# Attention scores from two fp32r parts on two row tiles, in place of three bf16 parts on one

### What is the reference?

```python
x = x + xattn(layernorm(x), ctx, ctx, Wq, Wk, Wv, Wo)   # the part that changes
x = x + mamba2(layernorm(x), ...)
x = x + experts(layernorm(x), ...)

def xattn(query, key, value, Wq, Wk, Wv, Wo):
    q = heads(query @ Wq, 32)                 # 32 heads of 16
    k = repeat(heads(key @ Wk, 8), 4)
    v = repeat(heads(value @ Wv, 8), 4)
    scores = einsum('bhqd,bhkd->bhqk', q, k) * 16 ** -0.5
    probs = softmax(scores)                   # over 2048 keys
    return merge(einsum('bhqk,bhkd->bhqd', probs, v)) @ Wo
```

### Which lines change?

Keys and queries are split in two fp32r parts. Three pairs (high-high, low-high, high-low) take 48 rows, and with the two rows of the maxima 50. Even key blocks of 128 lie with their stack on partitions 0 to 49, odd ones on partitions 64 to 113, so that even and odd blocks use different row tiles of the TensorE array; the queries are on both. A row pair takes one matmul in each tile; columns alternate between the tiles. The maxima come to the first tile by ScalarE as before, and GpSimd copies them to the second; GpSimd also zeroes them in a slot before `rows` reads it. The three split steps after the high part fall to one, the stacking takes 10 DMAs per head instead of 12, and the first `columns` of head 0 stand before the last block of the value projection's copy and between the rows of head 1.

```diff
-PAIRS = [(0, 0), (0, 1), (0, 2), (1, 0), (1, 1), (2, 0)]
-KROWS = HD * len(PAIRS)
+EVEN = SK // 2
+HALF = EVEN + QCOLS
+K_PART, Q_PART = (0, 1, 0), (0, 0, 1)
+ROWS_AT = (0, HD, 2 * HD + 2)
+TROWS = 3 * HD + 2
+TB = 64
+MAT, MROWS = 32, 2
-KQ_LOADS = 12 * 16
+KQ_LOADS = 10 * 16
...
+            def stack(i, tile, n, cols, part, done):
+                at = EVEN * tile
+                sp.dma_start(kq[TB * tile + ROWS_AT[n]:TB * tile + ROWS_AT[n] + HD, i % SLOTS,
+                                cols.start - at:cols.stop - at].bitcast(F32),
+                             parts[HD * i:HD * i + HD, part, cols].bitcast(F32)).then_inc(done, 16)
...
+            def maxima_to_odd(i):
+                s = i % SLOTS
+                pool.wait_ge(vslot_ready, min(KVH, SLOTS + max(0, i - 1)))
+                if i:
+                    pool.wait_ge(m_cleared, 2 * min(i, KVH - 2))
+                pool.wait_ge(m_copied, i + 1)
+                pool.tensor_copy(kq[mb, s, 0:QCOLS], kq[ma, s, EVEN:HALF]).then_inc(m_spread, 1)
+            def clear_maxima(i, s):
+                if i:
+                    pool.wait_ge(scores, NKB * i)
+                pool.wait_ge(m_spread, i + 1)
+                pool.memset(kqf[ma, s, EVEN:HALF], 0.0).then_inc(m_cleared, 1)
+                pool.wait_ge(m_cleared, 2 * i + 1)
+                pool.memset(kqf[mb, s, 0:QCOLS], 0.0).then_inc(m_cleared, 1)
+            for i in range(KVH):
+                maxima_to_odd(i)
+                if i + 2 < KVH:
+                    clear_maxima(i, (i + 2) % SLOTS)
+                if i and i + 2 < KVH:
+                    pool.wait_ge(m_cleared, 2 * i + 2)
+                    pool.wait_ge(pv_groups, 4 * i)
+                    v_slot(i + 2, (i + 2) % SLOTS)
...
             for n in range(5):
                 act.wait_ge(qk_psum, n + 1)
-                act.activation(parts[:, 0, chunks[n][0]], ps[:, chunks[n][1], :], ACT.Copy).then_inc(part1, 1)
-                second_part(n)
+                act.activation(part_of(0, chunks[n][0]), projected(*chunks[n]), ACT.Copy).then_inc(part1, 1)
...
-                dve.tensor_tensor(resid[:, chunks[n][0]], ps[:, chunks[n][1], :], parts[:, 0, chunks[n][0]],
-                                  ALU.subtract).then_inc(residual, 1)
-                third_part(n)
+                dve.tensor_tensor(part_of(1, chunks[n][0]), projected(*chunks[n]), part_of(0, chunks[n][0]),
+                                  ALU.subtract).then_inc(part2, 1)
...
-                for j in range(2):
-                    at = 1024 * half + 512 * j
-                    last = pe.matmul(ps[:, 2 * (c % 2) + j, :], kq[0:KROWS, s, KCOLS + P * r:KCOLS + P * r + P],
-                                     kq[0:KROWS, s, at:at + 512], start=True, stop=True)
+                pe.matmul(ps[:, 2 * (c % 2), :], kq[0:TROWS, s, EVEN + P * r:EVEN + P * r + P],
+                          kq[0:TROWS, s, 512 * half:512 * half + 512], start=True, stop=True)
+                last = pe.matmul(ps[:, 2 * (c % 2) + 1, :], kq[TB:TB + TROWS, s, P * r:P * r + P],
+                                 kq[TB:TB + TROWS, s, QCOLS + 512 * half:QCOLS + 512 * half + 512],
+                                 start=True, stop=True)
...
                 if b == 0:
                     pe.wait_ge(m_copied, i + 1)
+                elif b == 1:
+                    pe.wait_ge(m_spread, i + 1)
...
-                pe.matmul(ps[:, score_bank(s, b), :], kq[0:KROWS + MROWS, s, P * b:P * b + P],
-                          kq[0:KROWS + MROWS, s, KCOLS:], start=True, stop=True).then_inc(scores, 1)
+                half = P * (b // 2)
+                if b % 2:
+                    keys = kq[TB:TB + TROWS, s, QCOLS + half:QCOLS + half + P]
+                    queries = kq[TB:TB + TROWS, s, 0:QCOLS]
+                else:
+                    keys = kq[0:TROWS, s, half:half + P]
+                    queries = kq[0:TROWS, s, EVEN:HALF]
+                pe.matmul(ps[:, score_bank(s, b), :], keys, queries, start=True, stop=True).then_inc(scores, 1)
...
                     pe.wait_ge(ld_kq[(s + 2) % SLOTS], turns)
+                    pe.wait_ge(m_cleared, i * 2 + 2)
                     rows(i + 2, (s + 2) % SLOTS, 0)
...
             rows(1, 1, 0)
+            pe.wait_ge(ident_set, 1)
+            maxima_to_rows(0, SLOTS - 1)
+            project_v(3, 3)
+            pe.wait_ge(v_copied, 3)
+            columns(0, 0, 0, first=True)
             rows(1, 1, 1)
+            pe.wait_ge(v_copied, 4)
+            columns(0, 0, 1, first=True)
+            columns(0, 0, 2, first=True)
             rows(1, 1, 2)
-            pe.wait_ge(ident_set, 1)
-            pe.wait_ge(v_copied, 4)
-            maxima_to_rows(0, SLOTS - 1)
-            head_start(0, 0, first=True)
+            columns(0, 0, 3, first=True)
+            rows(1, 1, 3)
```

More of the change, by code:

```diff
@@ L40 @@
 SLOTS = 3
-PAIRS = [(0, 0), (0, 1), (0, 2), (1, 0), (1, 1), (2, 0)]
-KROWS = HD * len(PAIRS)
-MROWS = 2
+EVEN = SK // 2
+HALF = EVEN + QCOLS
+PART = SK + QCOLS
+K_PART, Q_PART = (0, 1, 0), (0, 0, 1)
[3 more added lines that the diff above has]
+MAT, MROWS = 32, 2
 WARM = 9
-KQ_LOADS = 12 * 16
+KQ_LOADS = 10 * 16
 KQ_EARLY = 12 * 16
@@ L133, in build @@
         wsel = small[:, 80:88]
-        B = sb("arena_b", [P, 12288])
+        with ExitStack() as early:
+            kqp = early.enter_context(nc.sbuf_tensor("kqp", [P, 2 * PART + SLOTS * HALF], F32R))
+        B = sb("arena_b", [P, 14336])
         with ExitStack() as early:
@@ L181, in build @@
         pb = pb_s.rearrange("p (b n) -> p b n", b=8)
[L182 to L186, removed]
+        (_, wq_s, wk_s, wv_s, vw_s) = carve(
+            B, [2 * PART + SLOTS * HALF, KC * DM, KC * P, KC * P, SLOTS * NKB * 32])
         wq = wq_s.rearrange("p (k n) -> p k n", k=KC)
@@ L189, in build, with by_parity, part_of, projected @@
         wv = wv_s.rearrange("p (k n) -> p k n", k=KC)
-        parts = sp_s.bitcast(BF16).rearrange("p (c n) -> p c n", c=3)
-        kq = kq_s.bitcast(BF16).rearrange("p (s n) -> p s n", s=SLOTS)
+        parts = kqp[:, 0:2 * PART].rearrange("p (c n) -> p c n", c=2)
+        kq = kqp[:, 2 * PART:].rearrange("p (s n) -> p s n", s=SLOTS)
+        kqf = kq.bitcast(F32)
+        def by_parity(ap):
+            return ap.rearrange("p (k q c) -> p k q c", k=2, q=2)
+        def part_of(c, t):
+            if t is None:
+                return parts[:, c, EVEN:HALF]
+            at = PART * c + 2 * P * t
+            return kqp[:, at:at + 2 * HALF].rearrange("p (q n) -> p q n", q=2)[:, :, 0:2 * P].rearrange(
+                "p q (k c) -> p k q c", c=P)
+        def projected(t, bank):
+            return ps[:, bank, :] if t is None else by_parity(ps[:, bank, :])
         vall = bc[:, :].rearrange("p (b h c) -> p b h c", b=NKB, h=KVH)
@@ L231, in build @@
             sem, ["ln_step", "rstd_ready", "xt_psum", "xt_copied", "xt_half"])
-        qk_psum, part1, residual, part2, part3 = map(sem, ["qk_psum", "part1", "residual", "part2", "part3"])
+        qk_psum, part1, part2, m_spread, m_cleared = map(
+            sem, ["qk_psum", "part1", "part2", "m_spread", "m_cleared"])
         v_psum, v_copied, vslot_ready = map(sem, ["v_psum", "v_copied", "vslot_ready"])
@@ L253, in build @@
         halves = (slice(0, DM // 2), slice(DM // 2, DM))
-        chunks = [(slice(512 * n, 512 * n + 512), n) for n in range(4)]
-        chunks.insert(QN, (slice(KCOLS, KCOLS + QCOLS), 7))
+        chunks = [(n, n) for n in range(4)]
+        chunks.insert(QN, (None, 7))
         block = ctx.enter_context(nc.Block())
@@ L276, in _, with stack_q, stack_k, stack_both @@
                 sp.dma_start(be_raw[at:at + NE, :], d["be"]).then_inc(ld_be, 16)
[L280 to L295, removed]
+            def stack(i, tile, n, cols, part, done):
[3 more added lines that the diff above has]
+                             parts[HD * i:HD * i + HD, part, cols].bitcast(F32)).then_inc(done, 16)
+            def stack_q(i, done, ns=range(3)):
+                for tile in range(2):
+                    for n in ns:
+                        stack(i, tile, n, slice(EVEN, HALF), Q_PART[n], done)
+            def stack_k(i, done, half=None, ns=range(3)):
+                for tile in range(2):
+                    at = HALF * tile
+                    cols = slice(at, at + EVEN) if half is None else slice(at + 512 * half, at + 512 * half + 512)
+                    for n in ns:
+                        stack(i, tile, n, cols, K_PART[n], done)
+            def stack_both(i, done):
+                for tile in range(2):
+                    stack(i, tile, 0, slice(EVEN * tile, EVEN * tile + HALF), 0, done)
             sp.wait_ge(part1, QN)
             sp.wait_ge(part2, QN)
-            sp.wait_ge(part3, QN)
-            stack_k(0, ld_kq_early, slice(0, KCOLS // 2))
+            stack_k(0, ld_kq_early, half=0)
             sp.wait_ge(part1, QN + 1)
             sp.wait_ge(part2, QN + 1)
-            sp.wait_ge(part3, QN + 1)
```

(55 more changed lines are left out.)

### Where does the old version spend its time?

The page is one execution under the profiler, slowest core; times in us unless marked ns, Lnnn a source line. Parts: engine busy times, 40 slices in busy tenths (PEclk is TensorE's granted clock), DMA queues, the critical chain, the costliest instruction groups (busy, mean ns, idle before and its releaser), DMA issues.

```text
span 393.4 us, 7857 instructions
## 1 busy us (share of the span) xinstructions
PE 379.2 (96%) x2673; PEld 274.7 (70%) x2673; DVE 291.2 (74%) x586; ACT 279.9 (71%) x491; POOL 140.4 (36%) x108
## 2 busy tenths in 40 slices
PE   6999899999999999998999999999999999899996
PEld 2668632323322246998999899999989999686786
DVE  0648678888888125797685978868696885988995
ACT  1241278887787742758996989699797968999822
POOL 0700100000000000036695767669585765661000
PEclk8999989999999999999999999999999999999999
DMA  7912496894550000589899696969969685370000
GB/s 243 391 40 42 72 310 178 330 352 143 151 150 2 1 2 0 200 327 418 347 337 397 237 371 237 397 271 343 395 237 372 232 340 216 125 302 0 0 2 27
DMA packets 12100, 83.90 MB, mean 213 GB/s; under 512 B 2880, under 2 KB 4288, under 8 KB 6064
## 3 DMA queue, kind: packets, MB, share of 16 engines
q1 hardware_dynamic: 12080, 83.64, 58.2%
HBM read 79.37 MB, written 0.33 MB: 203 GB/s over the span
## 4 chain that ended last, share of the span: by engine, by line
PE 80%; ACT 7%; DVE 6%; DMA 4%; issue 2%; POOL 0%; POOLq 0%; SPq 0%; ACTq 0%
PE ps L1217 27%; PE ps L1245 8%; PE ps L1038 8%; PE ps L1049 8%; PE ps L1015 7%; PE ps L1340 5%; PE ps L970 4%; PE ps L1003 4%; PE ps L1298 3%; DMA wo<-in_wout 2%; DVE arena_b L785 2%; DMA arena_a<-in_ctx 1%; PE ps L1282 1%; ACT wo_high L559 1%; PE ps L1176 1%
## 5 line engine op out<-in xcount | busy, mean ns | idle before, releaser
L697 DVE TENSOR_REDUCE small<-ps 128x1 f32<-128x1024 f32 x64 | 75.5, 1220 | 16.5 <-PE ps L1015 15.8
L437 POOL TENSOR_TENSOR wo_low<-wo,wo_high 128x1024 fp32r<-128x1024 f32 x30 | 71.0, 2390 | 31.3 <-ACT wo_high L559 15.8
L511 ACT ACTIVATE arena_a<-ps 128x512 f32<-128x512 f32 x128 | 67.2, 603 | 17.1 <-PE ps L1038 17.0
L1217 PE MATMUL ps<-xT,wg 128*128 128x128 f32 x576 | 67.1, 275 | 0.0
L1217 PEld LDWEIGHTS ps<-xT,wg 128*128 128x128 f32 x576 | 65.7, 192 | 0.0
L1217 PE MATMUL ps<-xT,wx 128*128 128x128 f32 x512 | 59.2, 276 | 0.0
L1217 PEld LDWEIGHTS ps<-xT,wx 128*128 128x128 f32 x512 | 57.8, 192 | 1.2 <-issue 1.2
L785 DVE SCALAR_TENSOR_TENSOR arena_b<-ps,cpar,arena_b 128x127 f32<-128x127 f32 (+2 forms) x168 | 44.3, 340 | 3.0 <-ACT arena_b L535 3.0
L559 ACT ACTIVATE wo_high<-wo 128x1024 fp32r<-128x1024 f32 x32 | 31.9, 1045 | 14.6 <-DMA wo<-in_wout 14.6
L1038 PE MATMUL ps<-arena_b 98*128 98x512 bf16 x128 | 40.6, 390 | 1.2 <-ACT arena_b L493 0.7
L431 POOL TENSOR_TENSOR arena_b<-arena_b,cscol 128x512 f32<-128x512 f32 x32 | 32.3, 1045 | 23.0 <-DMA arena_b<-cs_rows 23.0
(11 more groups left out here) (160 smaller groups left out, 621.7 us busy)
## 6 DMA issues: line engine op xcount, KB each, us to landing
wx<-in_wx SPq DMA_DIRECT2D x8, 2048.0 KB, 7.7
wg<-in_wg SPq DMA_DIRECT2D x8, 2048.0 KB, 9.0
wo<-in_wout SPq DMA_DIRECT2D x8, 2048.0 KB, 8.0
we<-in_we SPq DMA_DIRECT2D x8, 1024.0 KB, 10.1
arena_b<-cs_rows SPq DMA_DIRECT2D x8, 1024.0 KB, 8.1
arena_a<-in_ctx SPq DMA_DIRECT2D x3, 1024.0 KB, 12.5
arena_b<-arena_b SPq DMA_DIRECT2D x42, 64.0 KB, 2.3
wg<-in_wbc SPq DMA_DIRECT2D x1, 2048.0 KB, 11.8
```

The costliest lines, as they stand in the source:

```text
L437: pool.tensor_tensor(wo_l[:, 2 * q:2 * q + 2], wo_v[:, 2 * q:2 * q + 2], wo_h[:, 2 * q:2 * q + 2], ALU.subtract).then_inc(wol_ready, 1)
L511: act.activation(pb[:, b % 8], ps[:, score_bank(s, b), :], ACT.Exp, scale=SCALE).then_inc(probs, 1)
L697: dve.tensor_reduce(mx[:, c:c + 1], ps[:, 2 * (c % 2):2 * (c % 2) + 2, :], AX.XY, ALU.max).then_inc(row_maxed, 1)
L1217: last = pe.matmul(ps[:, banks + b // HB, P * (b % HB):P * (b % HB) + P], w[:, b, k], xT[:, k], start=k == 0, stop=k == KC - 1)
```

### How fast was the old version?

| what | before |
| --- | --- |
| time, median of 3 (lowest to highest) | 392.61 us (392.25 to 393.29) |
| profiled execution: time / span of the core | 395.22 us / 393.4 us |
| granted TensorE clock, mean | 0.991 |
| busy TensorE matmul / weight load | 379.2 us (96%) / 274.7 us (70%) |
| busy VectorE / ScalarE / GpSimd | 291.2 us (74%) / 279.9 us (71%) / 140.4 us (36%) |
| DMA moved | 83.90 MB, mean 213 GB/s |

### Faster or slower?

Change in run time: +1.5%.

The changed kernel takes 398.28 us (398.05 to 399.39) against 392.43 us for the kernel before beside it: ratio 1.015, 95% interval 1.0118 to 1.0181, slower by 5.85 us. The forecast was 384.5 us, faster. In what follows two executions that lie over 1.5% above the fastest of their kernel, one of the kernel before and one of an experiment, are in no median.

A forecast was written before the change was run, and what follows sets the result against it. The prediction took TensorE to bound the heads before the change and VectorE after it, at 10.6 us per head. Its sum was 392.6 - 7.4 (seven head periods) - 1.5 (start) + 0.8 (GpSimd's copies) = 384.5 us, range 380 to 391.

The forecast's parts named there:

- the sum: Whole kernel: 392.6 us, less 7.4 in seven head periods and 1.5 before the first head, plus 0.8, gives 384.5.
- the step from TensorE's work to the time of a head: Attention heads: TensorE needs about 9.3 us, VectorE becomes the bound at 10.6, saving about 1.05 us per head period.
- If the two tiles run side by side: Score matmuls in the heads: a row pair costs about 0.24 us instead of 0.43, saving 1.6 us per head.
- the strongest way to the other side: Heads: tiles do not overlap, 32 matmuls cost 0.02 us more each, GpSimd's copy stalls the queue: about 398 us; slower 0.18.
- The price of fp32r: Score matmuls in the heads: an fp32r matmul of 512 columns takes 0.24 us, hardly more than 0.22 in bf16.
- The price of GpSimd's copy: Second column matmul of each head waits for GpSimd's copy of the maxima, giving back some 0.1 us per head.
- The earlier start: Before the first head: row pairs, one split step less and earlier first columns give about 1.5 us.

### Why was the prediction wrong?

The prediction said: a pair of row matmuls on two tiles costs 0.24 us instead of 0.43, TensorE needs 9.3 us per head instead of 11.67, VectorE then bounds a head at 10.6 us, and with an earlier start the time is 384.5 us. It measured 398.28 us against 392.43. Two steps failed: the sum had no term for TensorE's clock, which makes the loss, and the step from TensorE's work to the time of a head, which takes away the gain.

**The main cause of the loss is TensorE's clock, which the sum did not have.** In the profiled execution of the changed kernel the granted clock is 0.50 (1.2 GHz) from 50 to about 67 us, in heads 0 and 1, and these two heads take 30.59 us instead of 23.21: +7.4 us, more than the whole loss. The mean clock of all four executions (0.978 to 0.982) has room for 14 to 17 us of it. Two things make it. The first is a wait: TensorE stands still for 1.94 us at the start of head 0, since the second column matmul needs GpSimd's copy of the maxima, which sits in GpSimd's queue behind value copies that wait for ScalarE. With nine unread matmuls in this idle time and nothing else changed, none of ten executions has the long stretch, seven hold the full clock, and the kernel takes 393.37 us: 4.9 of the 5.85 us are gone, though the copy is as late as before. With the copy moved ahead in GpSimd's queue instead, the kernel takes 395.17 us, and five of ten executions still lack about 14 us of full clock; those take 396.19, the others 393.54. So the wait makes the long stretch certain in these runs, and without it TensorE, which then waits for VectorE in between, has it every other time. The second is the new stream of 50-row fp32r matmuls on two tiles: the kernel before, given 1.51 us of idle time in the same place, lost its clock in all ten executions, but for 3 to 10 us only, and took 395.77 us. In no execution of the old stream did the long stretch appear. The new stream need not stay at the lower clock: in the trace with the copy first it was back after some 3 us. What decides between the two, the runs do not show.

The Trainium skill, page "TensorE: Matmul & The Clock Gate", section "Part 1: The HAM clock gate (the "warmup" mystery)", says that an idle array is throttled and that activity releases it. The fall after idle time agrees with this trace (0.07 us busy of 2, then 0.50). That activity releases it does not hold here in this form: from 50 to 66 us TensorE is shown as busy throughout at 0.50. What ends the stretch at 67 us, the runs do not show.

**"If the two tiles run side by side" was right, and the strongest way to the other side was right only in its number.** It gave 398 us for tiles that do not overlap and a copy that stalls the queue. The tiles do overlap: with all score matmuls on one tile a head takes 12.55 us instead of 11.49. The Trainium skill, on the same page, section "Part 3: Packing small matmuls — row/col tiling", says that matmuls on different row groups of the array run concurrently; the 1.06 us agree. The stall of the queue by the copy was on that side, but as a cost in itself, not as what drops the clock. That its number came out is luck.

**The step from TensorE's work to the time of a head failed.** I subtracted 2.4 us from TensorE and let VectorE take over at 10.6. The period at full clock fell only from 11.67 to 11.49 us, and the five heads 2 to 6 gained 0.80 us where the sum had 5 x 1.05, or 5.25. The runs split this up. The price of fp32r was too low: with all score matmuls on one tile a head takes 12.55 us, 0.88 above the bf16 kernel, where the sum had called 0.24 us per matmul hardly more than 0.22. The two tiles then bring TensorE's busy time down to 10.76 us per head, not to 9.3. And 0.73 us of the 11.49 are waits of TensorE: its matmuls wait for ScalarE's exponentials. VectorE does not take over: with its reduces halved, from 1221 to 690 ns each, the period stays at 11.48 us. What bounds a head is read from the chain of waits as the alternation of two engines in one queue: a product waits for an exponential, the next columns stand behind the product in TensorE's queue, and the next exponentials wait for those columns. ScalarE's exponentials, which the chain did not contain before, have 18.5% of it after. With three of four products halved a head takes 10.55 us in the one period at full clock, which supports this. It is a single period, and no run changed the order of the queue or the exponentials, so this last part is argued more than shown.

**The price of GpSimd's copy** was set at 0.1 us per head. In the steady heads nothing speaks against it (from 77 to 111 us of the trace no matmul waits for the copy), but in head 0 it was 1.94 us, because there the copy stands behind other work in GpSimd's queue, which the price left out. **The earlier start** was set at 1.5 us and is 1.24 between the two traces, and was lost again in that wait.

With the full clock the changed kernel is still not faster: with the idle time filled, executions at mean clock 0.999 or above have a median of 393.11 us, those of the kernel before 391.60. Five periods gain 0.80 us and the start 1.24; other parts take this back and more. Two are seen in single traces: the last head takes 0.43 us more, and head 0 takes 12.86 us at full clock (with the idle time filled and the reduces halved) against 11.54 before, where part of it even ran at the lower clock. The rest was not separated.

### What carries over to other kernels?

Before pricing a faster TensorE, look at what its in-order queue alternates with: if a product waits for an exponential and the next score matmul stands behind it, cutting the score matmuls can buy little, and an engine that looks nearly full need not be the next bound (here VectorE, busy 20.9 of 24 us, was not). Where a new dependency goes to another engine, read that engine's queue at the place where it starts up, not only in the steady loop. And treat TensorE's clock as a term of the sum: a kernel that fills its idle time can become faster by doing more, and one that does less can fall to half clock, as the kernel with halved products did in its one execution.

### What did the runs show of the hardware?

A stretch at 1.2 GHz can last long while TensorE is shown as busy: with halved products TensorE waited 1.32 us for a DMA, and the clock was 0.50 from 80 to 130 us with 9.76 to 10 us busy of every 10; the kernel with less work took 407.14 us. It need not last: the stream of 96-row bf16 matmuls was back at 2.4 GHz in about 3 us after an idle time in head 0, and so was the stream of 50-row fp32r matmuls in one trace. From execution to execution of one kernel the time at half clock differed, 3 to 7 us in five and 13 to 14 in the other five. A weight load of 50 x 128 in fp32r took 184 ns, one of 96 x 128 in bf16 about 97. And GpSimd needed 0.61 us for a copy of 2 x 512 elements.
